# A gated delta rule inside a macaron layer: diagonal pairs of quadrants in three of the recurrence's matmuls

## The diff under test

Predictions, deltas and updates use weight blocks of 64 x 64, which hold two quadrants on their diagonal and zeros beside it. The blocks lie in rings of two chunks (ttp, kTp, kEp); GpSimd zeroes them once, and DMAs from SyncE's queue, four or eight for each kind and step, fill the diagonal parts two steps ahead. The inverses come from memory chunk by chunk and no longer in two portions. ScalarE multiplies the values by beta, with a scale for each head and tile, where GpSimd did it in one instruction behind its part of the inverse. ScalarE's queue also sends half of the triangles and of the first inverses. The weights of the second feed-forward block are brought back in another order.

```diff
-    tt = at("tt", BR + 3 * SL, [P, INST, CH])
+    PER = NG * H
+    ttp = at("ttp", BR + 3 * SL, [P, 2, PER, PAIR])
+    kTp = at("kTp", BR + 3 * SL + 4 * 2 * PER * PAIR, [P, 2, PER, PAIR])
+    kEp = at("kEp", 26 * KB, [P, 2, PER, PAIR])
...
+    def stage_inverses(eng, c, quadrants):
+        for q in quadrants:
+            eng.dma_start(ttp[CH * q:CH * q + CH, c % 2, :, q % 2 * CH:q % 2 * CH + CH],
+                          inv_in[q, c * PER:(c + 1) * PER].rearrange("n s t -> s n t")).then_inc(s[f"tt_in{c % 2}"], 16)
...
             for c in range(NC):
...
+                    sp.wait_ge(s["r_ok"], NG * c)
+                    if c + 2 < NC:
+                        stage_keys(c + 2)
+                sp.wait_ge(s["d_ok"], NG * (c + 1))
+                if c + 2 < NC:
+                    stage_inverses(sp, c + 2, range(NQ))
+                if c < NC - 1:
+                    sp.wait_ge(s["su_ok"], NG * (c + 1))
+                    if c + 2 < NC - 1:
+                        stage_scaled(c + 2)
...
+        def stage_keys(c):
+            for q in range(NQ):
+                sp.dma_start(kTp[CH * q:CH * q + CH, c % 2, :, q % 2 * CH:q % 2 * CH + CH],
+                             kT[CH * q:CH * q + CH, c * NG:(c + 1) * NG, :].rearrange("p n (h d) -> p (n h) d", h=H)
+                             ).then_inc(s[f"kT_in{c % 2}"], 16)
+
+        def stage_scaled(c):
+            for q in range(NQ):
+                for g in range(NG):
+                    sp.dma_start(kEp[CH * q:CH * q + CH, c % 2, g * H:(g + 1) * H, q % 2 * CH:q % 2 * CH + CH],
+                                 qkv[CH * q:CH * q + CH, c * NG + g, QK:2 * QK].rearrange("p (h d) -> p h d", h=H)
+                                 ).then_inc(s[f"kE_in{c % 2}"], 16)
...
-        for sm, c in (("inv_a", slice(0, EARLY)), ("inv_r", slice(EARLY, NC))):
-            n = slice(c.start * NG * H, c.stop * NG * H)
-            for q in range(NQ):
-                sp.dma_start(tt[CH * q:CH * q + CH, n, :],
-                             inv_in[q, n].rearrange("n s t -> s n t")).then_inc(s[sm], 16)
-        sp.wait_ge(s["inv_r"], 16 * NQ)
+        for c in range(2):
+            stage_inverses(sp, c, (0, 1))
+        sp.wait_ge(s["pz_ok"], 2)
+        sp.wait_ge(s["kE_ok"], 1)
+        stage_scaled(0)
+        stage_scaled(1)
...
+            def each_pair(g):
+                for h in range(H):
+                    for r in range(0, P, PAIR):
+                        yield g * H + h, slice(r, r + PAIR), slice(h * DV, (h + 1) * DV)
...
-                for g, h, r, v in each([g]):
-                    mm = pe.matmul(ps[r, g, v], kT[r, c * NG + g, h * DK:(h + 1) * DK], S[r, c % 2, g, v],
-                                   start=True, stop=True)
+                pe.wait_ge(s[f"kT_in{c % 2}"], 16 * NQ * ((c + 1) // 2))
+                for i, r, v in each_pair(g):
+                    mm = pe.matmul(ps[r, g, v], kTp[r, c % 2, i, :], S[r, c % 2, g, v], start=True, stop=True)
...
-                for g, h, r, v in each([g]):
-                    mm = pe.matmul(ps[r, 2 + g, v], tt[r, (c * NG + g) * H + h, :], R[r, g, v],
-                                   start=True, stop=True)
+                pe.wait_ge(s[f"tt_in{c % 2}"], 16 * NQ * (c // 2 + 1))
+                for i, r, v in each_pair(g):
+                    mm = pe.matmul(ps[r, 2 + g, v], ttp[r, c % 2, i, :], R[r, g, v], start=True, stop=True)
...
-                for g, h, r, v in each([g]):
-                    mm = pe.matmul(ps[r, g, v], qkv[r, c * NG + g, QK + h * DK:QK + (h + 1) * DK],
-                                   dlt[r, g, v], start=True, stop=True)
+                pe.wait_ge(s[f"kE_in{c % 2}"], 16 * NQ * NG * (c // 2 + 1))
+                for i, r, v in each_pair(g):
+                    mm = pe.matmul(ps[r, g, v], kEp[r, c % 2, i, :], dlt[r, g, v], start=True, stop=True)
...
+            send_triangles(act, 2)
             silu_turned(FM - 1)
+            act.wait_ge(s["tq_ev"], 4 * FM)
+            act.wait_ge(s["beta_ok"], 1)
+            for n in range(NT):
+                for h in range(H):
+                    vv = qkv[:, n, 2 * QK + h * DV:2 * QK + (h + 1) * DV]
+                    e = act.activation(vv, vv, ACT.Copy, scale=small["beta"][:, n, h:h + 1])
+            e.then_inc(s["vb_ok"], 1)
+            act.wait_ge(s["pz_ok"], 1)
+            act.wait_ge(s["inv_w"], 16)
+            for c in range(2):
+                stage_inverses(act, c, (2, 3))
...
-        def weighted_values():
-            pool.wait_ge(s["tq_ev"], 4 * FM)
-            vv = qkv[:, :, 2 * QK:FEAT].rearrange("p n (h d) -> p n h d", h=H)
-            pool.tensor_tensor(vv, vv, small["beta"][:, :, :].unsqueeze(3).broadcast_to((P, NT, H, DV)),
-                               ALU.mult).then_inc(s["kE_ok"], 1)
+        def zero_pairs():
+            pool.wait_ge(s["tq_ok"], 4 * FM)
+            pool.memset(ttp[:, :, :, :], 0.0)
+            pool.memset(kTp[:, :, :, :], 0.0).then_inc(s["pz_ok"], 1)
+
+        def zero_scaled_pairs():
+            pool.wait_ge(s["inv_w"], 16)
+            pool.memset(kEp[:, :, :, :], 0.0).then_inc(s["pz_ok"], 1)
...
         attention()
+        zero_pairs()
         first_rows()
-        weighted_values()
+        zero_scaled_pairs()
```

More of the change, by code:

```diff
@@ L44 @@
 PAD = TAPS - 1
-EARLY = 2
+PAIR = 2 * CH
 POOL_ROWS = 3
@@ L280, in macaron @@
     kb = at("kb", YS, [P, NT // 2, QK])
-    tt = at("tt", BR + 3 * SL, [P, INST, CH])
+    PER = NG * H
+    ttp = at("ttp", BR + 3 * SL, [P, 2, PER, PAIR])
+    kTp = at("kTp", BR + 3 * SL + 4 * 2 * PER * PAIR, [P, 2, PER, PAIR])
+    kEp = at("kEp", 26 * KB, [P, 2, PER, PAIR])
+    assert 4 * 4 * PER * PAIR <= SL
     assert o >= BR + 4 * SL
@@ L347, in macaron @@
     names = (
-        "x_in0 x_in1 const_in rw_sh rw_sd rw_p0 rw_p1 rw_p2 rw_p3 rw_2 rgate rattn small_in x_out0 x_out1 tri_w tri_r inv_w inv_a inv_r "
+        "x_in0 x_in1 const_in rw_sh rw_sd rw_p0 rw_p1 rw_p2 rw_p3 rw_2 rgate rattn small_in x_out0 x_out1 tri_w tri_r inv_w tt_in0 tt_in1 kT_in0 kT_in1 kE_in0 kE_in1 "
         "init_ok zero_ok zeroed0 zeroed1 whi_sh whi_p whi_2 wlo_sh wlo_p wlo_v kept_ok back13 back2 wgt_hi wgt_lo attn_hi attn_lo wo_sc "
@@ L363, in macaron @@
         "cum_ok ge_ok rhsd_ok dec_ok kb_ok qk_ok kT_ok qT_ok mask_ok gm_ok gm_ev scaled_ok kE_ok "
-        "u_init row_ok inv_ok "
+        "u_init row_ok inv_ok vb_ok pz_ok "
         "r_ok R_ok d_ok dlt_ok o_ok o_ev su_ok S_ok "
@@ L385, in load_x, with send_triangles @@
                           ).then_inc(s[f"x_in{g}"], 16)
+    def send_triangles(eng, first):
+        done = 0
+        for groups in SENT:
+            n = slice(done * 8, (done + groups) * 8)
+            done += groups
+            eng.wait_ge(s["gm_ev"], done)
+            for q in (first, first + 1):
+                eng.dma_start(tri_out[q, n].rearrange("n s t -> s n t"),
+                              ltn[CH * q:CH * q + CH, n, :]).then_inc(s["tri_w"], 16)
+    def stage_inverses(eng, c, quadrants):
+        for q in quadrants:
+            eng.dma_start(ttp[CH * q:CH * q + CH, c % 2, :, q % 2 * CH:q % 2 * CH + CH],
+                          inv_in[q, c * PER:(c + 1) * PER].rearrange("n s t -> s n t")).then_inc(s[f"tt_in{c % 2}"], 16)
     block = ctx.enter_context(nc.Block())
@@ L421, in bring_back @@
             ups = [("w13h", 0), ("w13h", 1), ("w13l", 0)]
-            downs = [("w2h", 0), ("w2h", 1), ("w2l", 0), ("w2l", 1)]
             def fetch_up(name, k, e):
@@ L431, in bring_back @@
             for c in range(NC):
[L432 to L435, removed]
                 if c > 0:
-                    sp.wait_ge(s["ot_ok"], NG * c)
-                    mine = [i for i in range(3 * NE) if ((i + 1) * UP - 1) // (NG * FEAT) == c - 1]
-                    for i in mine[:2]:
+                    sp.wait_ge(s["r_ok"], NG * c)
+                    if c + 2 < NC:
+                        stage_keys(c + 2)
@@ new lines, in bring_back @@
+                sp.wait_ge(s["d_ok"], NG * (c + 1))
[5 more added lines that the diff above has]
+                        stage_scaled(c + 2)
+                if c == NC - 1:
+                    for piece in (1, 3, 5):
+                        fetch_down("w2l", 1, piece)
+                if c > 1:
+                    sp.wait_ge(s["o_ok"], c)
+                    if c in (2, 4, 6):
+                        fetch_down("w2h", 0, c - 1)
+                        fetch_down("w2h", 1, c - 1)
+                    sp.wait_ge(s["ot_ok"], NG * (c - 1))
+                    mine = [i for i in range(3 * NE) if min(((i + 1) * UP - 1) // (NG * FEAT), NC - 3) == c - 2]
+                    for i in mine[:3]:
@@ L440, in bring_back @@
                         fetch_up(*ups[i // NE], i % NE)
[L441 to L444, removed]
+                    sp.wait_ge(s["on_ok"], c)
                     for i in mine[3:]:
                         fetch_up(*ups[i // NE], i % NE)
-                if c in (1, 3, 5):
```

(39 more changed lines are left out.)

## What the kernel has to compute

```python
def _step(S, xs):
    qt, kt, vt, gt, bt = xs
    S = S * jnp.exp(gt)[..., None, None]
    pred = jnp.einsum('bhk,bhkv->bhv', kt, S)
    delta = (vt - pred) * bt[..., None]
    S = S + jnp.einsum('bhk,bhv->bhkv', kt, delta)
    return (S, jnp.einsum('bhk,bhkv->bhv', qt, S))
...
x = x + 0.5 * _L0_ffn_ref(_layernorm(x, axis=-1), ...)
x = x + _L0_attn_ref(_layernorm(x, axis=-1), ...)
x = x + 0.5 * _L0_ffn_ref(_layernorm(x, axis=-1), ...)
```

## The kernel as it stood

| | before |
|---|---|
| median of 3 runs, us | 736.33 |
| profiled execution, us | 732.49 |
| its span, us | 730.7 |
| TensorE busy, us | 501.8 (69%) |
| VectorE busy, us | 476.6 (65%) |
| ScalarE busy, us | 289.7 (40%) |
| GpSimd busy, us | 247.0 (34%) |

### Profiler output for the unedited kernel

The page is one execution under the profiler, slowest core; times in us unless marked ns, Lnnn a source line. Parts: engine busy times, 40 slices in busy tenths (PEclk is TensorE's granted clock), DMA queues, the critical chain, the costliest instruction groups (busy, mean ns, idle before and its releaser), DMA issues.

```text
span 730.7 us, 18631 instructions
## 1 busy us (share of the span) xinstructions
PE 501.8 (69%) x7054; PEld 455.9 (62%) x7054; DVE 476.6 (65%) x1006; ACT 289.7 (40%) x724; POOL 247.0 (34%) x231
## 2 busy tenths in 40 slices
PE   2677999999407999356000267777756779999993
PEld 1266998998305898246000256676745679999993
DVE  4887444476455758999799065767586465446665
ACT  4652454555125789531000011223242425555541
POOL 1558500440461000796398600000005352015135
PEclk9978899999855999688655598989886689999997
DMA  9993566786420000003300814242311225446435
GB/s 227 311 348 118 178 212 203 221 260 209 147 57 1 1 0 1 0 2 64 112 0 0 158 34 127 64 132 70 88 60 64 80 95 157 126 122 204 138 97 165
DMA packets 87114, 85.03 MB, mean 116 GB/s; under 512 B 34948, under 2 KB 79412, under 8 KB 86772
## 3 DMA queue, kind: packets, MB, share of 16 engines
q1 hardware_dynamic: 71936, 54.77, 26.8%
q0 software_dynamic: 6144, 16.79, 7.4%
q10 hardware_dynamic: 8948, 12.28, 5.3%
HBM read 42.35 MB, written 41.45 MB: 115 GB/s over the span
## 4 chain that ended last, share of the span: by engine, by line
PE 51%; DVE 13%; POOL 11%; DMA 9%; issue 8%; SPq 5%; ACT 3%; POOLq 0%; DVEq 0%; ACTq 0%
PE ps L377 11%; PE ps L378 11%; PE ps L379 11%; PE ps L631 3%; DMA xin<-sorted_x 3%; PE ps L668 3%; POOL U L1407 3%; POOL tmpP L1401 3%; DMA sorted_x<-zero 2%; POOL yg L1322 2%; PE ps L871 2%; PE ps L858 2%; DVE ysum L1668 2%; POOL sorted_x L1309 2%; SPq L406 2%
## 5 line engine op out<-in xcount | busy, mean ns | idle before, releaser
L1309 POOL DMA_INDIRECT sorted_x<-xn,posi x64 | 66.5, 1040 | 179.3 <-DVE posi L1568 154.1
L1322 POOL DMA_INDIRECT yg<-sorted_y,posi x64 | 61.2, 957 | 176.2 <-DMA sorted_y<-ysb 142.9
L1587 DVE TENSOR_TENSOR a<-sil,ps 128x176 f32<-128x176 f32 x124 | 41.5, 335 | 107.4 <-ACT sil L1036 107.4
L377 PE MATMUL ps<-w2h,al 88*128 (+1 forms) x248 | 82.0, 331 | 1.0 <-DVE al L1600 1.0
L1036 ACT ACTIVATE sil<-ps 128x176 f32<-128x176 f32 x124 | 39.4, 317 | 104.5 <-PE ps L379 104.3
L377 PE MATMUL ps<-w13h,xl 128*128 (+1 forms) x216 | 72.1, 334 | 4.5 <-issue 3.9
L378 PE MATMUL ps<-w2l,ah 88*128 (+1 forms) x248 | 71.2, 287 | 0.0
L378 PE MATMUL ps<-w13l,xh 128*128 (+1 forms) x216 | 71.2, 329 | 0.0
L379 PE MATMUL ps<-w13h,xh 128*128 (+1 forms) x216 | 71.0, 329 | 0.0
L379 PE MATMUL ps<-w2h,ah 88*128 (+1 forms) x248 | 70.9, 286 | 0.0
L858 PE MATMUL ps<-R,tt 32*32 32x64 f32 x768 | 15.4, 227 | 73.3 <-DVE R L1817 68.7
(11 more groups left out here) (232 smaller groups left out, 1411.5 us busy)
## 6 DMA issues: line engine op xcount, KB each, us to landing
xin<-sorted_x SPq DMA_DIRECT2D x92, 128.0 KB, 2.4
sorted_y<-ysb SPq DMA_DIRECT2D x92, 128.0 KB, 1.9
sorted_x<-zero SPq DMA_DIRECT2D x8, 736.0 KB, 13.8
kept_w13h<-w13h ACTq DMA_DIRECT2D x18, 176.0 KB
kept_w13l<-w13l ACTq DMA_DIRECT2D x18, 176.0 KB
w13l<-kept_w13l SPq DMA_DIRECT2D x18, 176.0 KB, 2.7
w13h<-kept_w13h SPq DMA_DIRECT2D x18, 176.0 KB, 3.7
r<-in_L_ffn_w_dram SPq DMA_DIRECT2D x16, 176.0 KB, 5.4
```

The costliest lines, as they stand in the source:

```text
L377: pe.matmul(dst, ll, rh, start=start, stop=False, **kw)
L1309: pool.indirect_dma_start(sorted_x[g][:, :], bass.IndirectOffsetOnAxis(ap=ffn[f]["posi"][:, g, n * TOP + k:n * TOP + k + 1], axis=0), rows ...
L1322: pool.indirect_dma_start(t["yg"][:, slot % GR, :], None, sorted_y[g][:, :], bass.IndirectOffsetOnAxis(ap=ffn[f]["posi"][:, g, n * TOP + k ...
L1587: v.tensor_tensor(t["a"][:, q % 2, :], t["sil"][:, q % 2, :], ps[:, q % 2, HID:UP], ALU.mult).then_inc(s["a_ok"], 1)
```

## Forecast, written ahead of the run

The prediction took the chain of waits in the recurrence to run on TensorE nearly all the time. From 736 us it took 13 us for the loop and 4 us for the start, giving 719 us, range 702 to 738.

## Measured

The changed kernel takes 714.97 us, the median of four runs from 713.25 to 718.37; the kernel before took 735.62 us beside it. The profiled execution has a span of 711.1 us, against 730.7 us before.

A forecast was written before the change was run, and what follows sets the result against it.

The forecast's parts named there:

- The count sets the rate: Recurrence steps on TensorE: matmul count sets the rate, some 15 ns each, so three halved runs save 2.2 us a step.
- The forecast's own doubt: Same runs of matmuls: if streaming of columns through each block of rows sets the rate, the halved count saves nothing there.
- The "issue" stretches as waits for instructions: TensorE in each step: some 4 us of instruction waits, of which about a quarter, 1 us, goes with the removed instructions.
- Beta moved to ScalarE and the start of the recurrence: Ahead of the loop: GpSimd's 10.45 us multiplication moves to idle ScalarE; deltas at about 409.5, saving about 4 us.
- The refills of the rings two steps ahead: SyncE's queue in the loop: sixteen small transfers a step, in 128-byte pieces, mostly hidden, possibly meeting instruction fetches and weights.
- The way to 750 us: In the loop: small pieces lengthen issue stretches to 3 us each, 64-row blocks no faster, losing 2 us a step; slower 0.14.
- its 13 us: The loop's gain: faster matmul runs and fewer instruction waits, 22 us over seven steps, counted at 60%.

## Review

### Why the time fell, and what the prediction had right and wrong

The main cause is that TensorE waits less for its own instructions. The recurrence sends small matmuls so fast that TensorE is through 256 instructions (128 matmuls with their weight loads) in about 2 us and then stands until the next 16 KB block of program has come. Before, these waits added up to 26.5 us in the recurrence; with 2,112 instructions fewer the same five products wait 10.6 us, and the time from the first deltas to the second feed-forward block falls from 159.1 to 140.9 us. With the narrow blocks alone put back, and everything else of the change kept, the waits were 29.8 us, that stretch was 157.35 us, and the kernel took 732.84 us, a ratio of 0.9977 (0.9914 to 1.0039) to the kernel before. That the gain hangs on the shape of the blocks, which changes the count of instructions and not the time of a run of matmuls, is shown by this run. That the waits are refills is shown by the DMA records of the kernel before: where the waits come one behind the other, 3.45 us apart, one 16 KB packet of the instruction queue lies between each two, at times the only packet on any queue. In all that queue has 60 packets before, 52 after, and 60 with the narrow blocks put back. Wide blocks with the old order of the weight transfers were not run, so what the new order adds beside them stays open.

The 15.9 us less of waiting are not the 18.2 us by which the stretch shrank. The new waits for the rings that hold the wide blocks took back 8.0 us (5.3 for keys, 2.7 for scaled keys). TensorE's busy time in the stretch fell by 6.4 us (112.7 to 106.3), and smaller waits by some 4 us. The busy time fell with the clock: the 144 matmuls of the output projection, which the change leaves alone, took 51.7 us before and 45.0 after. In the kernel before, each of the three longest waits for instructions (3.73, 3.17 and 3.49 us, beside weight transfers that kept the DMA engines 87 to 89% busy) is followed by 5.4 to 6.5 us at a granted clock of 0.50 to 0.51, the lower of the two levels (1.2 GHz of 2.4), 17.9 us in all. In the changed kernel the clock is 1.00 from 425 to 520 us. Read so, part of the price of the long waits came behind them; that they brought the lower clock about, no run shows. But the clock alone doesn't give the gain: with the narrow blocks put back the projection took 45.6 us, and the kernel was as slow as before. Against that kernel the changed one has 19.2 us less of instruction waits, 5.3 us more of waits for keys and 1.6 us less busy time, and its stretch is 16.4 us shorter.

The forecast, 719 us in a range of 702 to 738, holds the measured 714.97 us. Its steps fared differently:

- "The count sets the rate": the forecast reckoned 15 ns for each matmul, so that half as many would save 2.2 us a step, of which it counted the greater part. This step missed. 48 wide matmuls take 1.54 us where 96 narrow ones took 1.47 us. The forecast's own doubt was right, that halving the count may save nothing. In either form each block of rows gets 24 matmuls of 64 columns in a run, four blocks of 32 rows or two of 64 side by side, and each takes 1.47 / 24 = 61 or 1.54 / 24 = 64 ns. Whether the streaming of the columns or the loading of the weights sets that time, no run separates. The Trainium skill, "TensorEngine Tiling (Array Packing)", section "Theoretical Speedup", gives up to fourfold for dimensions up to 32 and twofold up to 64. The trace agrees with the ratio of the two: pairing halves the count and also halves what runs side by side.
- The "issue" stretches as waits for instructions: the mechanism was right, and its size was the term that was mis-sized. The forecast took 4 us a step and let a quarter of it go, in proportion to the instructions, 1 us a step or 7 us in all before its discount. 15.9 us went. The wait isn't in proportion to the instructions: a block is fetched while the one before it runs, and only the excess is waited for. In the kernel before, a block of narrow matmuls ran about 2 us and was followed by 1.47 us of waiting, and one of about 4.5 us, with longer matmuls of the projection in it, by none. With wide blocks among them, 256 instructions ran 3.0 us (429.66 to 432.69) and were followed by 0.74 us.
- Beta moved to ScalarE and the start of the recurrence, 4 us: this missed. The end of the inverse was read at 399.83 us, from a list of the chain's longest pieces that leaves short ones out; it was 403.89 us, so GpSimd's 10.45 us ran beside the inverses' way through memory. With beta alone moved to ScalarE the kernel before took 734.6 us, a ratio of 1.0033 (0.9986 to 1.0081). In the changed kernel the first deltas come 8.64 us after the inverse instead of 10.99, but the first updates wait for scaled keys until 418.66 us, 14.2 us after it, against 13.5 before. Nothing is left of it.
- The refills of the rings two steps ahead, "mostly hidden": right. Without them (the first chunks' blocks then serve for all) the kernel took 710.31 us beside 713.9 with them, and the recurrence was 2.2 us shorter. The waits for keys went, but TensorE's waits for instructions rose from 4.3 to 11.5 us.
- The way to 750 us, by refills that lengthen the waits for instructions while wide matmuls run no faster: half of its condition came true, since they do run no faster. But the waits did not lengthen; the longest fell from 3.7 to 1.5 us.

That the sum came out near is in good part luck. Of its 13 us the larger share was for faster runs of matmuls, which did not come, and its 4 us for beta came to nothing. In their place stood about 16 us of instruction waits, which it had counted at a fraction, and a higher clock and the new waits for the rings, for which it had no term.

### What to carry to other kernels

Where a stretch of many tiny matmuls shows "issue" waits, count the instructions between two of them; if the count is constant or a multiple of one number, fewer instructions for the same array time can be a gain, though the matmuls themselves run no faster. Price a wait in a lump by what hides it, not in proportion to the count, and look for the next wait right behind it before removing a transfer or an instruction: beta on GpSimd and the refills of the rings both stood in front of another wait of much their own length. And find the end of a stage in the timeline itself, since a list of the longest pieces of a chain can stop several us early.

### What the runs showed of the hardware

TensorE stood still at multiples of 256 instructions when these ran out in about 2 us: for 1.47 us where nothing else moved on the DMA queues, and for up to 3.7 us beside weight transfers, with one 16 KB packet on the instruction queue for each 256 instructions. Behind the three longest of these waits the granted clock was 0.50 to 0.51 for 5.4 to 6.5 us. Four blocks of 32 rows and two of 64 rows gave nearly the same time for one row of products (61 and 64 ns for 64 columns in float32), so the pairing of quadrants bought no array time at all.
